# A decoder layer on one core: key high and low parts in one scores matmul for the first query tile, and head, z and routing work in another order

## The chip, the cores and the metric

One Trainium2 chip, one of its cores. The metric is the device time of one launch in microseconds (us). The engines are TensorE (PE; its weight loads are a stream of their own, PEld), VectorE (DVE), ScalarE (ACT), GpSimd (POOL) and SyncE (SP, which issues all DMAs here). Each runs its own instructions in order and waits on semaphores.

## The reference

The input x is 4 batches of 256 tokens of width 256, all float32. Three residual stages follow each other, each ended by a layer normalisation.

- Causal attention with 16 heads of width 128: for each batch and head, softmax(q k^T / sqrt(128) + mask) v, then the output projection, summed over heads.
- A sparse similarity: from the context (4 x 256 x 64) q and k by two 64 x 64 weights, sim = q k^T, the 76 largest of each row kept, a sigmoid of them made symmetric, and `(1 - gamma) * x + gamma * A`.
- A mixture of 32 experts (hidden 96): top 8 of the router's softmax, the lower four rerouted to the most similar of the upper four where that similarity is at least 0.5; `y += (silu(x Wg) * (x Wu)) Wd * weight` over all experts.

```
scores = einsum('bhse,bhme->bhsm', q, k) * scale          # 256 x 256 of each batch and head
scores = where(causal, -1e9, scores); pattern = softmax(scores)
z = einsum('bhsm,bhme->bhse', pattern, v); out = einsum('bhse,hde->bsd', z, W_O)
```

## The kernel before

**Precision.** A float32 matrix is held as a high part (the value rounded to fp32r, by a copy on ACT) and a low part (value minus high part, on DVE or POOL). A product is three matmuls into one PSUM region, high x high, high x low, low x high: the helper `three` (L1195 to L1199). So every product of the attention and of the experts shows in the profile as L1197, L1198, L1199.

**The attention** is a loop of 64 slots, called slots 0 to 63 below, on all engines (`for n in range(ITEMS)`: ACT L829, DVE L1113, PE L1406, POOL L651). Item n is a batch (n % 2) of a head (n % 4 // 2 of a pair of heads n // 4). In slot n PE does, in this order: `score(n)`, a "fill" (a product that makes q, k or v of the next heads, in banks bank_f0 and bank_f1 by turns), `turn_probs(n-1)` (L1331, three transposes of the normalised probabilities), at even n `project_out(n//2-2)` and at odd n a second fill, and `weigh_values(n-2)` (z, in bank_z). Extra jobs of the other two stages are put in at the places that the tables PE_EXTRA, ACT_EXTRA, DVE_EXTRA and POOL_EXTRA name; "start", "early", "mid" and "end" are places within a slot.

**The scores** of an item are two query tiles of 128. The first sees 128 keys (the causal mask hides the rest), the second 256. `score` (L1311) calls `three` twice: three matmuls with 128 moving columns, then three with 256, in 384 columns of a bank_s. `mask_and_min` (L928) on DVE reads each tile once (L933 for the first, L935 for the second), adds the mask, scales and finds the row minimum. `exponent` (L743, L747) on ACT waits for both tiles, `inverse_sum` (L938, L941) on DVE, `normalise` (L536, L541) on POOL, and then PE turns the result; `turned_hi_out` and `turned_rest` make its high and low parts.

**z.** `z_top(u)` (L755) on ACT copies bank_z when the items 2u and 2u+1 are weighed, `z_rest(u)` (L947) on DVE makes the low part, and `project_out(u)` on PE waits for it. Both stand at the start of slot 2u+4, ahead of `exponent` and `mask_and_min`. The low part of a fill, `fill_rest` (L911) on DVE, frees its bank for the fill after the next.

**Order.** Each engine's order is written out by hand; nothing plans it. `pieces_of_slot` (L315) says in which slot ACT makes the high part of a weight piece (`piece_hi`) and POOL its low part (`piece_lo`). `topk_steps` puts the steps of the 76 largest (L961 to L967) in DVE's gaps, TOPK_OF_SLOT says how many a slot has.

**Head, transition and tail.** In the head SP issues the first weights, x, and the context (L453 to L461), and ACT makes high parts in the order of L811 to L827. After slot 63 the experts run in blocks (`for n in range(3, NBLOCKS)`), the second half's normalisation and routing between them: POOL's `inverse_of` (L616 to L623) makes a reciprocal root that PE's `turn(2)` (L1267) depends on through ACT, DVE and POOL. The tail is L894 to L899 on ACT, L1183 to L1191 on DVE and the stores L497 to L503 on SP, which go out in the order batch 1, 0, 2, then the two tiles of batch 3.

## Time and profile before

| | |
|---|---|
| runs (3) | 528.25 us median, 527.92 to 529.31 |
| profiled execution | 528.89 us, its span 527.1 us |
| PE, PEld busy | 514.5 us (98%), 464.7 us (88%) |
| DVE, ACT, POOL busy | 351.4 (67%), 305.1 (58%), 340.5 (65%) |
| granted TensorE clock | 0.997 on the mean |
| attention slots 0 to 63 | 14.6 to about 312 us |
| experts | to 521.3 us, tail to 527.1 us |

A matmul's recorded span covers its latency, so matmuls overlap in the records and PE looks busy even where it takes longer than it must. What counts is the distance from one start to the next.

### The profile page before, as it was taken

How to read it: one execution, taken by the hardware profiler on the slowest of the kernel's cores; microseconds unless marked ns; L12 is line 12 of the kernel's file. 1: busy time of each engine (PE TensorE's matmuls, PEld its weight loads, DVE VectorE, ACT ScalarE, POOL GpSimd, SP SyncE). 2: the span in 40 equal slices, each digit the busy share in tenths (PEclk: the TensorE clock that was granted, in tenths of full speed). 3: DMA queues.
4: the chain of work that ended last, by engine and by line, in shares of the span. 5: the costliest groups of instructions: out<-in, count | busy, mean ns of one | idle time of the engine just before them, and what ended most of it. 6: DMA issues, size and time to landing. Idle time of an engine off the chain costs nothing. (4 is left out here: it accounts for less than half of the span.)

```text
span 527.1 us, 10443 instructions
## 1 busy us (share of the span) xinstructions
PE 514.5 (98%) x3436; PEld 464.7 (88%) x3436; DVE 351.4 (67%) x961; ACT 305.1 (58%) x746; POOL 340.5 (65%) x396
## 2 busy tenths in 40 slices
PE   7999999999999999999998999999999999999995
PEld 5899999899999999999988988788888888888895
DVE  2588778888877888878987536774535444444466
ACT  4977777768777776677766564673333333322225
POOL 4876777768677696776676654788935555623334
PEclk9999999999999999999999999999999999999998
DMA  8642122133222112211210053252044343321012
GB/s 192 211 162 60 31 72 61 35 107 100 58 66 71 61 52 61 71 46 48 70 33 21 12 180 106 75 176 71 20 147 130 92 124 101 93 65 60 31 46 86
DMA packets 27381, 43.46 MB, mean 82 GB/s; under 512 B 4160, under 2 KB 11968, under 8 KB 27328
## 3 DMA queue, kind: packets, MB, share of 16 engines
q1 hardware_dynamic: 27328, 42.79, 27.5%
q8 instruction: 28, 0.46, 0.3%
q14 instruction: 25, 0.20, 0.1%
HBM read 41.60 MB, written 1.18 MB: 81 GB/s over the span
## 5 line engine op out<-in xcount | busy, mean ns | idle before, releaser
L675 POOL TENSOR_TENSOR silu_c<-silu_g,cw 128x512 f32<-128x512 f32 (+1 forms) x52 | 63.6, 1223 | 87.1 <-ACT silu_g L857 55.4
L541 POOL TENSOR_SCALAR probs_n<-probs,inv_sum,zero 128x128 f32<-128x128 f32 (+1 forms) x128 | 63.8, 509 | 73.7 <-DVE inv_sum L941 72.5
L904 DVE TENSOR_TENSOR h_lo<-h_sb,h_hi 128x512 fp32r<-128x512 f32 (+1 forms) x52 | 59.6, 1146 | 71.3 <-ACT h_hi L865 71.2
L747 ACT ACTIVATE probs<-s_neg,row_min 128x128 f32<-128x128 f32 (+1 forms) x128 | 57.3, 448 | 79.9 <-DVE row_min L935 79.8
L904 DVE TENSOR_TENSOR qk_lo<-bank_f,qk_hi 128x512 fp32r<-128x512 f32 x64 | 44.1, 690 | 9.4 <-ACT qk_hi L716 9.3
L525 POOL TENSOR_TENSOR wf_lo<-wf_raw,wf_hi 128x768 fp32r<-128x768 f32 x24 | 49.3, 2054 | 0.3 <-ACT wf_hi L769 0.3
L857 ACT ACTIVATE silu_g<-bank_s 128x512 f32<-128x512 f32 (+1 forms) x26 | 14.7, 564 | 52.7 <-PE bank_s L1199 52.7
L525 POOL TENSOR_TENSOR v_lo<-v_raw,v_hi 128x512 fp32r<-128x512 f32 x32 | 41.3, 1290 | 3.4 <-ACT v_hi L728 3.3
L857 ACT ACTIVATE silu_g<-bank_f 128x512 f32<-128x512 f32 (+1 forms) x26 | 14.6, 563 | 48.3 <-PE bank_f L1199 48.3
L1197 PE MATMUL bank_a<-wo_hi,z_hi 128*128 128x256 f32 x128 | 38.5, 301 | 2.0 <-DVE z_lo L904 2.0
L865 ACT ACTIVATE h_hi<-h_sb 128x512 fp32r<-128x512 f32 (+1 forms) x52 | 30.8, 593 | 15.8 <-DVE h_sb L1150 15.8
L1197 PE MATMUL bank_f<-xt_hi,wf_hi 128*128 128x512 f32 (+1 forms) x104 | 39.6, 381 | 0.2 <-ACT silu_g L857 0.2
L1197 PE MATMUL bank_s<-xt_hi,wf_hi 128*128 128x512 f32 (+1 forms) x104 | 39.6, 380 | 0.0
L1198 PE MATMUL bank_f<-xt_lo,wf_hi 128*128 128x512 f32 (+1 forms) x104 | 39.2, 376 | 0.0
L1198 PE MATMUL bank_s<-xt_lo,wf_hi 128*128 128x512 f32 (+1 forms) x104 | 39.2, 376 | 0.0
L1199 PE MATMUL bank_s<-xt_hi,wf_lo 128*128 128x512 f32 (+1 forms) x104 | 39.1, 376 | 0.0
L1199 PE MATMUL bank_f<-xt_hi,wf_lo 128*128 128x512 f32 (+1 forms) x104 | 39.1, 376 | 0.0
L1197 PE MATMUL bank_s<-qk_hi 128*128 128x128 f32 (+1 forms) x128 | 38.7, 303 | 0.0
L1197 PE MATMUL bank_f<-wv_hi,xt_hi 128*128 128x256 f32 x128 | 37.2, 291 | 0.0
L716 ACT ACTIVATE qk_hi<-bank_f 128x512 fp32r<-128x512 f32 x64 | 37.1, 579 | 0.3 <-PE bank_f L1199 0.3
L904 DVE TENSOR_TENSOR pt_lo<-bank_t,pt_hi 128x384 fp32r<-128x384 f32 x64 | 35.2, 550 | 2.5 <-ACT pt_hi L753 2.5
L1199 PE MATMUL bank_a<-wo_hi,z_lo 128*128 128x256 f32 x128 | 36.0, 281 | 0.0
(234 smaller groups left out, 1886.8 us busy)
## 6 DMA issues: line engine op xcount, KB each, us to landing
wf_raw<-w_ffn SPq DMA_DIRECT2D x24, 384.0 KB, 3.9
cw<-combine_dram SPq DMA_DIRECT2D x29, 192.0 KB, 2.8
raw_b<-w_qk SPq DMA_DIRECT2D x16, 256.0 KB, 2.7
raw_v<-w_v SPq DMA_DIRECT2D x16, 256.0 KB, 2.6
raw_o<-w_o SPq DMA_DIRECT2D x32, 128.0 KB, 2.2
raw_a<-w_qk SPq DMA_DIRECT2D x15, 256.0 KB, 2.7
cw<-combine_dram SPq DMA_DIRECT2D x30, 128.0 KB, 2.9
cw<-combine_dram SPq DMA_DIRECT2D x33, 64.0 KB, 2.7
```

What stands on the lines that cost most here:

```text
L525: return pool.tensor_tensor(dst, src, hi.bitcast(F32), ALU.subtract)
L541: pool.tensor_scalar(dst[:, part], probs[:, part], inv_sum[:, j:j + 1], zero[:, 0:1], ALU.mult, ALU.add).then_inc(norm_done, 1)
L675: pool.tensor_tensor(silu_c[n % 2][:, part], silu_g[n % 2][:, part], cw[n % CW_BUFS][:, part], ALU.mult).then_inc(silu_c_done, 1)
L716: act.activation(fill_views(f)[0], bank_of(("fill", f)), ACT.Copy).then_inc(qk_hi_done, 1)
L747: act.activation(probs[:, part], s_neg[:, part], ACT.Exp, bias=row_min[:, j:j + 1], scale=-1.0, accum_out=row_sum[:, j:j + 1]).then_inc(ex ...
L857: act.activation(silu_g[n % 2][:, part], gate_up_banks[n % 2][0][:, part], ACT.Silu).then_inc(silu_done, 1)
L865: act.activation(hidden_views(n)[0], h_sb[n % 2][:, part], ACT.Copy).then_inc(h_hi_done, 1)
L904: return dve.tensor_tensor(dst, src, hi.bitcast(F32), ALU.subtract)
L1197: pe.matmul(dst, ah, bh, start=start, stop=False, skip_group_check=True)
L1198: pe.matmul(dst, ah, bl, start=False, stop=False, skip_group_check=True)
L1199: return pe.matmul(dst, al, bh, start=False, stop=stop, skip_group_check=True)
```

## The change

Six things change; the arithmetic is the same but for the order of additions in the first tile's scores.

1. **Scores.** q and k of a head lie in one tile `qk_split` with high and low parts side by side in a strided view. The first query tile's high part is multiplied with the keys' high and low parts in one matmul of 256 moving columns (two segments of 128), whose low half stands in columns 128 to 256 of bank_s; a matmul of 128 columns adds low x high. The second tile's three matmuls write columns 256 to 512. Five matmuls take the place of six.
2. **DVE** adds the mask to the low half first (`s_hl`, 128x128), then does the second tile, then the first tile with `s_hl` in the mask's place. `masked` still counts two.
3. **Order of ACT in a slot.** At even n >= 4 `exponent` stands behind `v_copy` or the first `fill_hi`; `z_top(u)` moves from the start of slot 2u+4 to near the end of slot 2u+3, ahead of that slot's weight pieces. DVE does the first `fill_rest` straight after `mask_and_min` where n % 4 == 2.
4. **Routing and normalisation steps** move by a slot or less (the tables), `is_best` goes from `best_of` to `move`, which moves to (56, "early"), adjacency 3 to (58, "mid"). On POOL the `inverse` steps of blocks 3 and 4 go ahead of `ffn_lo`.
5. **Head.** SP waits for x's first half ahead of the load of v, and for its second half ahead of the context's weights; ACT makes q0's high part ahead of v's.
6. **Tail.** DVE does `last_stats(3)` ahead of `last_inverse(2)` and `last_shift(2)`; ACT does `last_root(3)` ahead of `last_norm(2)`.

```diff
 DVE_EXTRA = {
...
-    (17, "end"): [("xt_lo", 1, 0)], (21, "end"): [("xt_lo", 1, 1)],
+    (18, "end"): [("xt_lo", 1, 0)],
+    (22, "end"): [("xt_lo", 1, 1)],
...
-    (38, "end"): [("shift", 0, 0)], (40, "end"): [("mix", 0)], (41, "end"): [("mix", 1), ("stats", 1, 0)],
-    (42, "mid"): [("symmetric", 2)], (43, "mid"): [("stats", 1, 1), ("moments", 1, 0)],
+    (38, "end"): [("shift", 0, 0)],
+    (41, "end"): [("mix", 0)],
+    (42, "mid"): [("symmetric", 2)],
+    (42, "end"): [("mix", 1), ("stats", 1, 0)],
+    (43, "end"): [("stats", 1, 1), ("moments", 1, 0)],
...
-    (55, "end"): [("best", 0), ("move", 0)], (57, "end"): [("symmetric", 3)], (58, "end"): [("taken", 0)], (59, "end"): [("prim", 0)],
+    (55, "end"): [("best", 0)],
+    (56, "early"): [("move", 0)],
+    (58, "mid"): [("symmetric", 3)],
...
 POOL_EXTRA: norm 0 and norm 1 from (38, "end"), (39, "end") to (39, "end"), (40, "end")
...
             load_piece("b", 0)
+            sp.wait_ge(in_xt[0], 16)
             load_piece("v", 0)
+            sp.wait_ge(in_xt[1], 16)
             sp.dma_start(wctx_raw[:], w_ctx).then_inc(in_wctx, 16)
...
+                if n in (3, 4):
+                    run(POOL_AFTER[n])
                 if n in SPLIT_BLOCK:
                     ffn_lo(SPLIT_BLOCK[n])
-                run(POOL_AFTER.get(n, ()))
+                if n not in (3, 4):
+                    run(POOL_AFTER.get(n, ()))
...
             piece_hi("b", 0)
+            fill_hi(HEAD_FILLS[0])
             piece_hi("v", 0)
-            fill_hi(HEAD_FILLS[0])
...
             for n in range(ITEMS):
                 first, second = fills_of_slot(n)
-                if n % 2 == 0 and n >= 4:
-                    z_top(n // 2 - 2)
-                exponent(n)
+                if n % 2 or n < 4:
+                    exponent(n)
                 if n % 4 == 0:
                     v_copy(n // 4, 0)
                 elif first:
                     fill_hi(first)
+                if n % 2 == 0 and n >= 4:
+                    exponent(n)
...
-                for k, q in pieces_of_slot(n):
-                    piece_hi(k, q)
+                if n % 2 == 0:
+                    pieces(n)
                 if n % 4 == 1:
                     v_copy(n // 4, 1)
                 elif second:
                     fill_hi(second)
+                if n % 2 and 3 <= n < ITEMS - 1:
+                    z_top(n // 2 - 1)
+                    pieces(n)
+                elif n % 2:
+                    pieces(n)
...
             last_norm(1)
             last_root(2)
+            last_root(3)
             last_norm(2)
-            last_root(3)
...
-                dve.tensor_tensor_reduce(out=s_neg[:, 0:P], in0=bank[:, 0:P], in1=mask[:, P:], scale=-SCALE,
+                dve.tensor_tensor(s_hl[:], bank[:, P:2 * P], mask[:, P:], ALU.add).then_inc(low_masked, 1)
+                dve.tensor_tensor_reduce(out=s_neg[:, P:], in0=bank[:, 2 * P:], in1=mask[:], scale=-SCALE,
+                                         scalar=3.0e38, op0=ALU.add, op1=ALU.min, accum_out=row_min[:, 1:2]).then_inc(masked, 1)
+                dve.wait_ge(low_masked, n + 1)
+                dve.tensor_tensor_reduce(out=s_neg[:, 0:P], in0=bank[:, 0:P], in1=s_hl[:], scale=-SCALE,
                                          scalar=3.0e38, op0=ALU.add, op1=ALU.min, accum_out=row_min[:, 0:1]).then_inc(masked, 1)
-                dve.tensor_tensor_reduce(out=s_neg[:, P:], in0=bank[:, P:3 * P], in1=mask[:], scale=-SCALE,
-                                         scalar=3.0e38, op0=ALU.add, op1=ALU.min, accum_out=row_min[:, 1:2]).then_inc(masked, 1)
...
+                first = fills_of_slot(n)[0]
+                if n % 4 == 2 and n >= 4 and first:
+                    fill_rest(first)
                 run(DVE_EXTRA.get((n, "early"), ()))
                 due = topk_steps(2)
                 inverse_sum(n)
                 due = topk_steps(1)
-                first = fills_of_slot(n)[0]
-                if n % 4 and first:
+                if (n % 2 or n == 2) and first:
                     fill_rest(first)
...
             last_add(3)
+            last_stats(3)
             last_inverse(2)
             last_shift(2)
-            last_stats(3)
...
-                for r in range(2):
-                    tok, keys = slice(off + r * P, off + (r + 1) * P), slice(off, off + (r + 1) * P)
-                    ins = three(bank[:, (0, P)[r]:(P, 3 * P)[r]], (hi[:, 0, tok], lo[:, 0, tok]),
-                                (hi[:, 1, keys], lo[:, 1, keys]), r == 0, r == 1)
-                ins.then_inc(scored, 1)
+                first, second, keys = slice(off, off + P), slice(off + P, off + 2 * P), slice(off, off + 2 * P)
+
+                pe.matmul(bank[:, 0:2 * P], hi[:, 0, first], qk_split[a][:, :, 1, first], start=True, stop=False, skip_group_check=True)
+                pe.matmul(bank[:, 0:P], lo[:, 0, first], hi[:, 1, first], start=False, stop=False, skip_group_check=True)
+                three(bank[:, 2 * P:], (hi[:, 0, second], lo[:, 0, second]), (hi[:, 1, keys], lo[:, 1, keys]), False, True).then_inc(scored, 1)
```

## Rows read from the trace of the kernel before

**Rows 1.** Stretches: us, then PE, PEld, DVE, ACT, POOL busy, clock, DMA.

```profile
14.60:308.00 293.40, 291.36 (x2124) 270.64 (x2123) 231.56 (x767) 212.49 (x578) 212.21 (x274) 1.00 0.23 67
```

**Rows 2.** PE's timeline, slot 42: start, length, what; matmuls of one scores job.

```profile
205.81 0.27 PE L1197 MATMUL bank_s<-qk_hi 128*128 128x128 f32 x1
...
206.14 0.34 PE L1197 MATMUL bank_s<-qk_hi 128*128 128x256 f32 x1
206.31 0.28 PE L1198 MATMUL bank_s<-qk_lo,qk_hi 128*128 128x256 f32 x1
206.43 0.28 PE L1199 MATMUL bank_s<-qk_hi,qk_lo 128*128 128x256 f32 x1
206.55 0.39 PE L1197 MATMUL bank_f<-xt_hi,wa_hi 128*128 128x512 f32 x1
```

**Rows 3.** Timeline of the weight loads of the same scores job.

```profile
205.75 0.19 PEld L1197 LDWEIGHTS bank_s<-qk_hi 128*128 128x128 f32 x1
205.86 0.19 PEld L1198 LDWEIGHTS bank_s<-qk_lo,qk_hi 128*128 128x128 f32 x1
```

**Rows 4.** DVE's groups by form, 15 to 308 us: busy, mean ns, idle before.

```profile
L933 DVE CUSTOM_DVE_ANT_0 s_neg<-bank_s,mask 128x128 f32<-128x128 f32 x63 | 17.9, 284 | 13.7 <-PE bank_s L1199 13.3
...
L1024 DVE TENSOR_TENSOR logits<-bank_f,logits_lo 128x128 f32<-128x128 f32 x1 | 0.3, 280 | 0.0
```

**Rows 5.** Slot 32: PE's first start, then ACT, POOL and PE, from three timelines.

```profile
160.14 0.27 PE L1197 MATMUL bank_s<-qk_hi 128*128 128x128 f32 x1
...
162.25 0.40 ACT L747 ACTIVATE probs<-s_neg,row_min 128x128 f32<-128x128 f32 x1 [1.31 <-DVE row_min L935]
...
163.85 0.98 POOL L541 TENSOR_SCALAR probs_n<-probs,inv_sum,zero 128x128 f32<-128x128 f32 x2 [2.16 <-DVE inv_sum L941]
...
166.83 0.49 PE L1331 MATMUL bank_t<-ident,probs_n 128*128 128x128 f32 x3
```

**Rows 6.** Waits of PE in total: us, times, longest.

```profile
PE bank_a L1197 <- DVE z_lo L904: 2.0, 3, 1.7
```

**Rows 7.** Timelines of DVE, then of PE, at slot 56, with idle before.

```profile
274.79 1.11 DVE L1056 TENSOR_REDUCE best<-cand 128x128 f32<-128x512 f32 x1
275.93 1.26 DVE L1059 TENSOR_TENSOR is_best<-cand,best 128x512 f32<-128x512 f32 x1
...
277.44 0.68 DVE L904 TENSOR_TENSOR z_lo<-bank_z,z_hi 128x512 fp32r<-128x512 f32 x1
...
278.18 0.39 PE L1197 MATMUL bank_a<-wo_hi,z_hi 128*128 128x256 f32 x1 [1.71 <-DVE z_lo L904]
```

**Rows 8.** Timelines of POOL, then of PE, after the attention.

```profile
324.15 1.85 POOL L525 TENSOR_TENSOR wf_lo<-wf_raw,wf_hi 128x768 fp32r<-128x768 f32 x1
...
337.07 0.63 PE L1267 MATMUL bank_a<-ident,xs 128*128 128x128 f32 x4 [0.79 <-DVE xs L1007]
...
339.78 0.39 PE L1197 MATMUL bank_t<-wf_hi,h_hi 128*128 128x256 f32 x1 [0.25 <-DVE h_lo L904]
```

**Rows 9.** Head: timelines of PE, ACT and DVE, with idle before.

```profile
11.67 0.50 PE L1197 MATMUL bank_f<-xt_hi,wb_hi 128*128 128x512 f32 x1 [1.24 <-DVE qk_lo L904]
...
13.17 0.63 ACT L705 ACTIVATE ctx_hl<-ctx_raw 128x512 fp32r<-128x512 f32 x1 [1.49 <-DMA ctx_raw<-ctx_t]
...
14.32 0.69 DVE L904 TENSOR_TENSOR qk_lo<-bank_f,qk_hi 128x512 fp32r<-128x512 f32 x1 [1.91 <-ACT qk_hi L716]
...
15.27 0.28 PE L1197 MATMUL bank_f<-wv_hi,xt_hi 128*128 128x256 f32 x1
```

**Rows 10.** DMA issues by line: count, KB each, median us from issue to landing.

```profile
ctx_raw<-ctx_t SPq DMA_DIRECT2D x2, 256.0 KB, 7.6
```

**Rows 11.** Tail: timelines of DVE, ACT and SP's queue.

```profile
522.33 0.74 DVE L1086 BATCH_NORM_STATS2 stats<-xs 128x6 f32<-128x256 f32 x2
...
522.45 1.09 ACT L891 ACTIVATE xs<-xs,shift,rstd 128x256 f32<-128x256 f32 x2 [0.43 <-DVE shift L1175]
...
524.40 0.85 SPq L503 DMA_DIRECT2D out<-xs  x2
```

More of the change, by code:

```diff
@@ L110 @@
-    (42, "mid"): [("symmetric", 2)], (43, "mid"): [("stats", 1, 1), ("moments", 1, 0)],
-    (44, "mid"): [("shift", 1, 0)], (44, "end"): [("norm", 0)],
-    (46, "mid"): [("turned_lo", 0)], (49, "end"): [("turned_lo", 1)], (50, "mid"): [("logits", 0)],
-    (50, "end"): [("top", 0)], (51, "end"): [("choose", 0)], (52, "end"): [("secondary", 0)], (53, "end"): [("sums", 0)], (54, "end"): [("inverse", 0)],
-    (55, "end"): [("best", 0), ("move", 0)], (57, "end"): [("symmetric", 3)], (58, "end"): [("taken", 0)], (59, "end"): [("prim", 0)],
@@ L115 @@
-    (COMBINE_SLOT, "mid"): [("combine", 0)]}
+    (1, "early"): [("proj_lo", 0)],
+    (2, "early"): [("proj_lo", 1)],
+    (3, "end"): [("gamma",)],
+    (5, "end"): [("proj_lo", 2)],
+    (9, "end"): [("proj_lo", 3)],
+    (18, "end"): [("xt_lo", 1, 0)],
+    (22, "end"): [("xt_lo", 1, 1)],
+    (30, "mid"): [("symmetric", 0)],
+    (34, "mid"): [("symmetric", 1)],
+    (35, "start"): [("add", 0)],
+    (35, "early"): [("add", 1)],
+    (36, "end"): [("stats", 0, 0)],
+    (37, "end"): [("stats", 0, 1), ("moments", 0, 0)],
@@ new lines @@
+    (38, "end"): [("shift", 0, 0)],
[3 more added lines that the diff above has]
+    (43, "end"): [("stats", 1, 1), ("moments", 1, 0)],
+    (44, "mid"): [("shift", 1, 0)],
+    (44, "end"): [("norm", 0)],
+    (46, "mid"): [("turned_lo", 0)],
+    (49, "end"): [("turned_lo", 1)],
+    (50, "mid"): [("logits", 0)],
+    (50, "end"): [("top", 0)],
+    (51, "end"): [("choose", 0)],
+    (52, "end"): [("secondary", 0)],
+    (53, "end"): [("sums", 0)],
@@ L122 @@
              48: [("last_add", 1)], 49: [("last_stats", 1)]}
-POOL_EXTRA = {(6, "end"): [("scale", 0)], (9, "end"): [("scale", 1)], (13, "end"): [("scale", 2)], (15, "end"): [("scale", 3)],
-              (37, "end"): [("inverse", 0, 0)], (43, "end"): [("inverse", 1, 0)], (38, "end"): [("norm", 0)], (39, "end"): [("norm", 1)],
-              (50, "end"): [("index", 0)], (53, "end"): [("mask", 0), ("exp", 0)], (54, "end"): [("weights", 0)],
-              (56, "end"): [("kept", 0), ("take", 0, 0)], (57, "end"): [("take", 0, 1)], (58, "end"): [("each", 0)], (59, "end"): [("combine", 0)]}
+POOL_EXTRA = {
+    (6, "end"): [("scale", 0)],
+    (9, "end"): [("scale", 1)],
+    (13, "end"): [("scale", 2)],
+    (15, "end"): [("scale", 3)],
+    (37, "end"): [("inverse", 0, 0)],
+    (39, "end"): [("norm", 0)],
+    (40, "end"): [("norm", 1)],
+    (43, "end"): [("inverse", 1, 0)],
+    (50, "end"): [("index", 0)],
+    (53, "end"): [("mask", 0), ("exp", 0)],
+    (54, "end"): [("weights", 0)],
+    (56, "end"): [("kept", 0), ("take", 0, 0)],
+    (57, "end"): [("take", 0, 1)],
+    (58, "end"): [("each", 0)],
+    (59, "end"): [("combine", 0)],
+}
 POOL_AFTER = {3: [("inverse", 0, 1)], 4: [("inverse", 1, 1)], 7: [("index", 1)], 8: [("mask", 1)], 9: [("exp", 1), ("weights", 1)], 10: [("kept", 1), ("take", 1, 0)],
```

44 lines of the change are left out of this document (32 added, 12 removed).

## The prediction

> **What bounds the kernel now.** I read the stretches first, then PE's timeline start by start, then PE's waits, and at last the other engines at the places of the change. In the slots PE is busy for 291.36 of 293.40 us, DVE for 231.56 [rows 1]. Busy PE alone proves little, since the records overlap. The starts show more: the three matmuls of a scores job with 128 columns fill 205.81 to 206.14, 0.11 us each, and those with 256 columns start at 206.31, 206.43 and the next job at 206.55, 0.12 us each [rows 2]. Half the columns cost nearly the same time. The loads of the weights go at the same pace, 205.75 and 205.86, 0.11 us apart [rows 3]. So a matmul of 128 columns here is paid by its weight load, one of 256 about equally by load and columns. The only waits of PE that the profile names in the slots are 2.0 us for z's low part [rows 6]; 1.24 us for a bank lie in the head [rows 9]. PE sets the pace, and what takes PE instructions away shows in the time, as long as nobody else becomes late.
>
> **Scores on PE.** The job now starts at 205.81 and the next begins at 206.55, 0.74 us for six matmuls [rows 2]. After the change two of the three 128-column matmuls become one of 256: two paces of 0.11 go, one of 0.12 comes, 0.10 us less. 64 items give 6.4 us. The rounding of the starts (0.01 us) leaves 5.8 to 7.0. The moving operand in two segments of 128 columns is in no row; its nearest is the 256-column matmul in one segment, 0.12 us. I take that, since both segments are contiguous and of 512 B, and keep as bounds 0.11 (the load alone) and 0.17 (206.14 to 206.31, the first 256-column matmul after one of 128 [rows 2]): with the latter the saving is 3.2 us.
>
> The Trainium skill (TensorE: Matmul & The Clock Gate, Back-to-back issue gap) gives for an isolated warm matmul N/2.4 + 2.5 ns, 56 ns at 128 columns and 109 at 256, by which two small ones and a large one cost the same and 64 merges save 0.2 us, an estimate from that page. The distance of 0.11 us for 128 columns [rows 2, 3] speaks against it here; its section on LDWEIGHTS (columns / 1.2, 107 ns for 128) agrees with the 0.11.
>
> **The added DVE work.** One addition of 128x128 from PSUM and SBUF. The same form is there once, the logits' sum: 280 ns; L933 on the same size 284 [rows 4]. In the timeline successive DVE records overlap by some 0.07 us, so 0.21 us each, 64 x 0.21 = 13.4 us, at most 0.28 each with no overlap, and no less than 0.2, since L933 of the same size is not shorter. The wait on low_masked is covered by the second tile's pass between. DVE is idle for 61.8 us of 293.4, which is 0.97 us a slot [rows 1]. It needs 0.21 more, and the slots get 0.10 shorter: 0.31 of 0.97. On the mean it is hidden. It costs where DVE is already late, below.
>
> **The chain of an item** gets longer. In slot 32 the exponent starts at 162.25, POOL ends the normalisation at 164.83, and PE turns at 166.83: 2.0 us of slack [rows 5]. The change takes 0.21 of it for the addition and 0.10 for the shorter slot. On even slots the exponent stands behind the copy of the first fill: PE ends that fill some 2.2 us after the slot's start (0.64 of scores, 12 matmuls at 0.12, 0.16 to land), the copy takes 0.5 us, so the exponent starts at 2.7 instead of 2.1 (162.25 against the slot's start at 160.14). That is 0.6 us, and where DVE's fill_rest and two top-k steps now stand ahead of the reciprocal, up to 0.5 more. 2.0 - 0.31 - 1.1 leaves 0.6 us: hidden. In return z_top no longer waits behind one or two copies of weight pieces in odd slots.
>
> **Waits for z's low part.** 2.0 us in three places, 1.71 of it in slot 56, where best, is_best and moved (274.79 to about 277.44) hold up z_rest [rows 6, 7]. is_best and moved (1.5 us) now come behind z_rest and the mask. z_rest ends 1.5 us earlier, less three slots of 0.31 us by which the busy DVE falls behind: about 1.1 us of the wait stay. What is late next is that slot's reciprocal, with is_best ahead of it: that delays it by 1.5 us more, against some 0.7 us of slack that I put there (an estimate from the 2.0 of slot 32 [rows 5] less what slot 56's DVE is late), so PE's turn of item 56 waits some 0.8 us. So 1.7 us become 1.9 there. The two smaller waits (2.0 less 1.71) are behind xt_lo, moved off the z slots: 0.3 us gone. In slots 42 to 48 DVE and ACT are near the edge (mix and stats moved into slot 42's end): I put 0.4 us of new waits there. Together +0.3 us, from -1.5 (all of the old ones vanish) to +3.
>
> **After the attention.** POOL's wf_lo takes 1.85 us ahead of the reciprocal root, and PE waits 0.79 us for what follows from it and 0.25 right after [rows 8]. With the order turned the root is done over 1 us earlier (it must still wait for DVE's moments), twice, so both waits go: -1.0 us. wf_lo is later by the same amount; its user is several blocks on. From 0 to -1.3.
>
> **Head.** PE waits 1.24 us for bank_f0, until ACT has done v's high part and then q0's [rows 9]. With q0 first that wait goes. But the gain is capped: the v fill at 15.27 needs q1's low part, which ends at 15.01 because ACT sits in its order before the context, landed at 13.15 [rows 9]. So 0.3 us come out, if the context lands as before. SP now issues v and the context later, after x's halves have landed, the context by an estimated 3 us (it landed 7.6 us after its issue on the median [rows 10], far more than its bytes need, so it was queued behind the other loads and most of the delay costs nothing). The landing may move by 0.8 us either way: -0.3 us, from -1.1 to +0.5; if all 3 us came through, +2.7. Queued behind SP's waits are v, wctx, the context and the later pieces; nobody needs those sooner than the context.
>
> **Tail.** last_stats(3), at 522.33 [rows 11], no longer stands behind a reciprocal and a shift, 0.24 us, and so batch 3's tiles come that much earlier. But last_norm(2), 1.09 us on ACT and started at 522.45 [rows 11], now waits for last_stats(3), last_inverse(2), last_shift(2) and last_root(3): start about 523.5, end 524.6. SP stores batch 2 ahead of batch 3's tiles, and its last two issues start at 524.40 and about 524.8 (0.85 us for both) [rows 11]; now they would be the second and third after 524.6, the last at 525.35. +0.5 us, between 0 and +0.8.
>
> **Sum.** -6.4 (scores) +0.3 (z and turns) -1.0 (POOL's order) -0.3 (head) +0.5 (tail) = -6.9 us on the profiled 528.89 (span 527.1 and 1.8 around it), that is 522.0. That execution was 0.64 us above the median of the three, so against 528.25 it is 521.3; I take 521.3.
>
> **Rivals.**
> - *DVE or ACT give back a part.* In slots 36 to 57 DVE carries the normalisation and routing steps, as the ones in slot 55 [rows 7], and 22 slots x 0.31 = 6.8 us of new need meet little room there. If half of it turns into waits of PE, 3.4 us are lost: 524.7. For it: the 1.71 us wait [rows 7]. Against: no other long wait of PE in 64 slots [rows 6].
> - *Slower.* The exponent's later place on the 30 even slots. From the point where the new delay exceeds the 2.0 us of slack [rows 5], each even slot stretches by the rest. Slower by over 1.6 us takes 8.5 / 30 = 0.28 us a slot, a delay of 2.3 us where I count 1.4. DVE 0.9 us late in every even slot would do it, for instance because fill_rest, now right behind the mask, waits for ACT with the top-k steps queued behind it. At 0.3 us: 530.3. Against it: DVE's 0.97 us idle a slot.
> - *The merge saves nothing on PE*, because columns count alone or the two segments read at half pace: 6.4 us fall away, 527.7. The 0.11 pace speaks against it [rows 2, 3].
> - *All stalls vanish too:* -6.9 -1.8 -0.8 (head) = 518.7.
>
> **Chances.** Forecast 0.60 (519.5 to 523); part given back 0.20 (523 to 526.5); merge saves nothing 0.05; slower 0.07; all stalls vanish 0.08. The range holding 8 in 10 leaves out slower, the nothing case and the edges: 518.3 to 525.0. A measurement of this kernel tells about 0.3% (1.6 us) from no change. Faster by more: 0.60 + 0.08 + 0.19 = 0.87; within it 0.06; slower 0.07.
>
> **What the profile after would show.** Five matmuls in a scores job and about 0.64 us from its first start to the next job's (right), over 0.70 (the two segments cost). The 128x128 addition at about 280 ns, DVE's idle in the slots down from 61.8 to some 42 us. PE's waits for z_lo near 1.5 us in all and new ones for probs_n in slot 57; none of over 0.3 us before slot 40. No wait of PE before L1267. In the tail L503's two stores right behind that of batch 2. The prediction is wrong if waits for probs_n or z_lo show in most slots, or if the distance between scores stays 0.74.

## The result and the profile after

The changed kernel took 524.89 us on the median of four runs (524.01 to 525.20), the kernel before 528.30 beside it: ratio 0.9923, 95% interval 0.9908 to 0.9938. That is faster, by 3.4 us on the medians, where 7 us were forecast; it lies at the top of the range (525.0), 0.1 us inside it. The profiled execution took 524.01 us with a span of 522.2, the lowest of the four; its granted clock was 0.998, the other three had 0.993 to 0.995 and spans 0.9 to 1.2 us longer.

The sum was made against the trace, so it is settled there first. Four marks on PE's timeline cut each span: the start of the first scores job, the start of the last (slot 63), the end of the last matmul, and the span's end.

| us | before | after | difference | forecast |
|---|---|---|---|---|
| to the first scores job | 14.58 | 13.42 | -1.16 | -0.3 |
| first to last scores job | 293.46 | 286.48 | -6.98 | -6.1 |
| to the last matmul's end | 213.29 | 215.87 | +2.58 | -1.0 |
| tail | 5.77 | 6.43 | +0.66 | +0.5 |
| span | 527.1 | 522.2 | -4.9 | -6.9 |

Three of the four stretches came out near the forecast or better. The third went the other way, by 3.6 us. PE's waits name the place. The rows are us in total, times, longest:

```profile
PE bank_a L1338 <- DVE xs L1076: 2.8, 1, 2.8
PE bank_f L1472 <- POOL mask L573: 2.3, 1, 2.3
PE bank_f L1268 <- DVE qk L971: 0.5, 1, 0.5
PE bank_t L1402 <- POOL probs_n L595: 0.3, 2, 0.2
...
PE bank_a L1268 <- DVE z_lo L971: 0.2, 1, 0.2
```

The wait for z's low part, 2.0 us in three places before [rows 6], is 0.2 in one. The 2.3 us for the mask lie at the start of both kernels. New is the first row: 2.8 us for DVE's normalisation, at the turn in block 6, where PE had waited 0.79 [rows 8].

The merge itself, in the stretch of slot 42 that answers to [rows 2] and [rows 3]. PE's timeline, then that of the weight loads (start, length, what):

```profile
199.64 0.33 PE L1389 MATMUL bank_s<-qk 128*128 128x256 f32 x1
199.81 0.22 PE L1390 MATMUL bank_s<-qk 128*128 128x128 f32 x1
199.87 0.33 PE L1268 MATMUL bank_s<-qk 128*128 128x256 f32 x1
200.04 0.28 PE L1269 MATMUL bank_s<-qk 128*128 128x256 f32 x1
200.16 0.28 PE L1270 MATMUL bank_s<-qk 128*128 128x256 f32 x1
200.28 0.40 PE L1268 MATMUL bank_f<-xt_hi,wa_hi 128*128 128x512 f32 x1
```

```profile
199.58 0.19 PEld L1389 LDWEIGHTS bank_s<-qk 128*128 128x128 f32 x1
199.69 0.19 PEld L1390 LDWEIGHTS bank_s<-qk 128*128 128x128 f32 x1
```

From 199.64 to 200.28 are 0.64 us, where it was 0.74. The starts within the job are uneven (0.17, 0.06, 0.17, 0.12 and 0.12 us apart), so the sum is what tells; the five loads go at 0.11 to 0.12 us each (199.58 and 199.69 are the first two), and in that sum the two segments cost nothing. The stretch of the slots and DVE's new group (before: [rows 1], [rows 4]; columns as there):

```profile
13.42:300.00 286.58, 285.28 (x2062) 263.53 (x2061) 237.00 (x830) 215.34 (x577) 212.53 (x273) 1.00 0.23 70
```

```profile
L1000 DVE TENSOR_TENSOR s_hl<-bank_s,mask 128x128 f32<-128x128 f32 x64 | 18.1, 284 | 9.7 <-PE bank_s L1270 9.5
```

DVE is idle for 49.6 us in the slots (286.58 less 237.00), from 61.8; some 42 were forecast. The new order by itself makes DVE less busy, 225.87 us in the slots of the run with everything but the merge (below), from 231.56. The addition takes 284 ns, as its nearest row had it.

Now the place of the loss. POOL's and DVE's timelines at the two reciprocal roots of blocks 3 and 4 (in brackets the idle time before, and what ended it):

```profile
317.77 1.02 POOL L677 TENSOR_TENSOR rstd<-var_eps,minus_half 128x4 f32<-128x4 f32 x1
318.77 1.83 POOL L579 TENSOR_TENSOR wf_lo<-wf_raw,wf_hi 128x768 fp32r<-128x768 f32 x1
...
327.48 1.01 POOL L677 TENSOR_TENSOR rstd<-var_eps,minus_half 128x4 f32<-128x4 f32 x1
328.46 1.80 POOL L579 TENSOR_TENSOR wf_lo<-wf_raw,wf_hi 128x768 fp32r<-128x768 f32 x1
```

```profile
318.83 1.79 DVE L1059 SCALAR_TENSOR_TENSOR shift<-mv,rstd 128x4 f32<-128x4 f32 x1 [0.75 <-POOL rstd L677]
...
328.53 1.75 DVE L1059 SCALAR_TENSOR_TENSOR shift<-mv,rstd 128x4 f32<-128x4 f32 x1 [1.00 <-POOL rstd L677]
330.32 0.73 DVE L1076 TENSOR_SCALAR xs<-xs,mv,rstd 128x256 f32<-128x256 f32 x2
```

The root is early, as meant. But DVE's shift, 4 elements a partition, takes 1.79 and 1.75 us, and each time it ends 0.02 us after wf_lo does (320.62 against 320.60, 330.28 against 330.26). In the kernel before, wf_lo stood ahead of the root, POOL was idle when the shift came, and the same instruction took 0.16:

```profile
327.91 0.16 DVE L990 SCALAR_TENSOR_TENSOR shift<-mv,rstd 128x4 f32<-128x4 f32 x1 [0.76 <-POOL rstd L623]
...
335.99 0.16 DVE L990 SCALAR_TENSOR_TENSOR shift<-mv,rstd 128x4 f32<-128x4 f32 x1 [1.00 <-POOL rstd L623]
```

So the theory to test: a DVE operation of this kind doesn't run beside POOL's wf_lo, it waits for its end. The main rival: the wait has another cause, in the inputs or in what comes before the FFN. The Trainium skill (SBUF — State Buffer, section "SBUF: two separate sides") states the theory as a rule: one pair of SBUF ports is shared by VectorE and GpSimd under an exclusive lock, taken by GpSimd's operations on one side and, on the other, by DVE's with two SBUF inputs or in a 2-port mode; whoever comes second waits for the whole instruction. The rows above agree with it, and I had not weighed it.

### The profile page after: what moved, and what is told of

The parts are those of the page before. It is cut to its first block and busy times, and to the rows that moved or that the text cites. A ratio compares the mean times of both kernels' runs of the same rounds, so it can differ in the third digit from the quotient of the medians.

```text
span 522.2 us, 10379 instructions
## 1 busy us (share of the span) xinstructions
PE 508.5 (97%) x3372; PEld 457.9 (88%) x3372; DVE 359.6 (69%) x1025; ACT 308.1 (59%) x746; POOL 340.7 (65%) x396
## 5 line engine op out<-in xcount | busy, mean ns | idle before, releaser
L971 DVE TENSOR_TENSOR qk<-bank_f,qk 128x512 fp32r<-128x512 f32 x64 | 44.2, 690 | 13.5 <-ACT qk L773 13.4
L773 ACT ACTIVATE qk<-bank_f 128x512 fp32r<-128x512 f32 x64 | 37.5, 586 | 19.8 <-PE bank_f L1270 19.7
L579 POOL TENSOR_TENSOR v_lo<-v_raw,v_hi 128x512 fp32r<-128x512 f32 x32 | 42.7, 1334 | 1.0 <-ACT v_hi L785 1.0
L1269 PE MATMUL bank_a<-wo_lo,z_hi 128*128 128x256 f32 x128 | 35.8, 280 | 0.0
```

Of the source, the lines that this page charges most:

```text
L579: return pool.tensor_tensor(dst, src, hi.bitcast(F32), ALU.subtract)
L773: act.activation(fill_views(f)[0], bank_of(("fill", f)), ACT.Copy).then_inc(qk_hi_done, 1)
L971: return dve.tensor_tensor(dst, src, hi.bitcast(F32), ALU.subtract)
L1269: pe.matmul(dst, ah, bl, start=False, stop=False, skip_group_check=True)
```

## The experiments

Medians in us, each beside the kernel before on the same chip, and the ratio with its 95% interval. "Slots" is the time from the first scores job to the last, "first" the start of the first, both from the trace of the run.

| run | median | before | ratio | first | slots |
|---|---|---|---|---|---|
| kernel after | 524.89 | 528.30 | 0.9923 [0.9908, 0.9938] | 13.42 | 286.48 |
| POOL's order back | 520.99 | 529.06 | 0.9853 [0.9836, 0.9869] | 12.48 | 286.63 |
| POOL's order alone | 531.98 | 529.06 | 1.0056 [1.0039, 1.0073] | 13.90 | 294.01 |
| POOL waits for shift | 524.45 | 529.06 | 0.9919 [0.9902, 0.9935] | 12.36 | 286.77 |
| POOL waits for norm | 521.59 | 528.12 | 0.9870 [0.9854, 0.9887] | 13.41 | 286.41 |
| merge alone | 529.45 | 529.06 | 1.0013 [1.0002, 1.0024] | 13.54 | 294.72 |
| merge, ACT's order | 526.25 | 528.12 | 0.9966 [0.9955, 0.9978] | 13.57 | 291.55 |
| merge, DVE's order | 537.70 | 528.12 | 1.0178 [1.0161, 1.0195] | 14.09 | 303.03 |
| all but the merge | 528.82 | 528.12 | 1.0025 [1.0014, 1.0037] | 12.38 | 291.52 |
| addition twice | 526.41 | 528.42 | 0.9963 [0.9951, 0.9974] | 13.04 | 289.07 |
| SP's waits alone | 527.53 | 528.42 | 0.9985 [0.9975, 0.9995] | 12.84 | 293.51 |
| ACT's q0 alone | 528.18 | 528.42 | 0.9998 [0.9983, 1.0014] | 13.29 | 293.40 |
| POOL and tail back | 520.17 | 528.42 | 0.9849 [0.9832, 0.9865] | 12.31 | 286.40 |

### POOL's order

**POOL's old order in the kernel after.**

```diff
-                if n in (3, 4):
-                    run(POOL_AFTER[n])
                 if n in SPLIT_BLOCK:
                     ffn_lo(SPLIT_BLOCK[n])
-                if n not in (3, 4):
-                    run(POOL_AFTER.get(n, ()))
+                run(POOL_AFTER.get(n, ()))
```

> The kernel after with one part undone: in blocks 3 and 4 POOL again does wf_lo ahead of the reciprocal root. Theory (a VectorE operation on SBUF alone is held while POOL works in SBUF beside it, so the new order makes DVE's shift of 128x4 last as long as wf_lo): the shift falls from 1.79 and 1.75 us to about 0.2, PE's wait before the turn in block 6 from 2.8 us to about 0.8, and the time by 2.0 to 2.8 us against the kernel after. Rival (the shift is late because its inputs, the root and the moments, are late, whatever POOL does beside it): the root comes still later in this order, so PE's wait stays at 2.8 us or grows, and the time is that of the kernel after or up to 1 us more.

520.99 us, ratio 0.9853. The line of the shift, from the view of one line (count: duration min/median/max in ns, first and last start), and PE's wait:

```profile
L1056 DVE SCALAR_TENSOR_TENSOR shift<-mv,rstd x4: 164/166/192, 185.9 to 327.0; 128x4 f32<-128x4 f32 x4
```

```profile
PE bank_a L1335 <- DVE xs L1073: 0.8, 1, 0.8
```

No shift takes over 0.19 us, and PE waits 0.8 again. From the last scores job to the last matmul it is 213.52 us, 2.35 less than in the kernel after, as the theory had it; the rival's wait of 2.8 or more is gone. The medians differ by more, 3.9 us. In this trace the first scores job starts 0.94 us earlier, in a head that the edit doesn't touch; the rest may be the clock of the executions that were not profiled, which is argued in the part on why the prediction was right or wrong.

**POOL's new order alone, in the kernel before.**

```diff
+                if n in (3, 4):
+                    run(POOL_AFTER[n])
                 if n in SPLIT_BLOCK:
                     ffn_lo(SPLIT_BLOCK[n])
-                run(POOL_AFTER.get(n, ()))
+                if n not in (3, 4):
+                    run(POOL_AFTER.get(n, ()))
```

> The kernel before with this one edit: in blocks 3 and 4 POOL does the reciprocal root ahead of wf_lo. My prediction gave it -1.0 us. Theory of the held shift: the shift grows from some 0.2 us to 1.7 or more twice, PE's waits ahead of the turn and of the next block grow from 1.0 us in all to 3 or more, and the time is 2 to 3 us above the kernel before. Rival (the wait in the kernel after comes from the changes before the FFN, which leave its order in another phase): within 0.5 us of the kernel before, or 1 us below.

531.98 against 529.06 us: one reordering, meant to save, costs 2.9 us by itself, inside the theory's 2 to 3. PE's wait is 2.8 us here too, so nothing ahead of the FFN (the experts' blocks) has to do with it, and the rival falls. The wait itself is 2.0 us longer than in the kernel before. In the profiled execution the clock is also at half from 338 to 342 us, behind the wait (0.74 and 0.50 in two stretches of 2 us), so not all of the loss is the wait's length.

**POOL waits for the shift.**

```diff
                 if n in (3, 4):
                     run(POOL_AFTER[n])
+                    pool.wait_ge(shift_done[n - 3], HALVES)
```

> The kernel after with one wait more: in blocks 3 and 4 POOL, done with the reciprocal root, waits for DVE's shift before it starts wf_lo, so the two no longer run beside each other; the root stays ahead. Theory: each shift takes about 0.2 us, PE's waits of 2.8 and 0.5 us fall to 0.3 or less in all, and the time is 2.5 to 3.4 us below the kernel after (521.5 to 522.4), 0.5 to 1.0 us below the kernel with POOL's old order. Rival 1 (the shift is long for a reason of its own): it stays at 1.8 us and the time is that of the kernel after. Rival 2 (the delay of wf_lo, some 0.5 us, holds up POOL's next silu product and through it PE): the wait moves to the next blocks and less than 1.5 us is gained.

524.45 us: no gain, where 3 were expected. My sentence that freeing the shift is enough was wrong, though not the lock. DVE's and POOL's timelines in block 4:

```profile
326.37 0.16 DVE L1060 SCALAR_TENSOR_TENSOR shift<-mv,rstd 128x4 f32<-128x4 f32 x1 [1.00 <-POOL rstd L677]
326.56 3.29 DVE L1077 TENSOR_SCALAR xs<-xs,mv,rstd 128x256 f32<-128x256 f32 x2
```

```profile
326.61 1.81 POOL L579 TENSOR_TENSOR wf_lo<-wf_raw,wf_hi 128x768 fp32r<-128x768 f32 x1 [0.28 <-DVE shift L1060]
328.38 1.32 POOL L729 TENSOR_TENSOR silu_c<-silu_g,cw 128x512 f32<-128x512 f32 x1
```

The shift is free at 0.16 us. The next two of DVE, the normalisations with one input in SBUF, now stand beside wf_lo and then silu_c, and take 3.29 us where the kernel after needs 0.73 (at 330.32, above). The victim moved on by one instruction; PE waits 2.7 us. The record of the first normalisation begins 0.05 us before wf_lo's, so the starts in the records don't tell which of the two holds the other.

The clock is in the same trace. Stretches of 2 us, with PE's busy time and the granted clock (third number from the end):

```profile
330.00:332.00 2.00, 2.00 (x8) 1.71 (x9) 2.00 (x1) 0.60 (x1) 1.53 (x1) 0.62 0.65 216
332.00:334.00 2.00, 2.00 (x9) 1.60 (x9) 0.68 (x2) 0.00 (x0) 0.00 (x0) 0.53 0.80 225
```

PE's timeline in it:

```profile
330.00 0.64 PE L1339 MATMUL bank_a<-ident,xs 128*128 128x128 f32 x4 [2.69 <-DVE xs L1077]
...
333.00 1.04 PE L1339 MATMUL bank_a<-ident,xs 128*128 128x128 f32 x4
```

After the wait the clock stands at half, the lower of its two levels (1.2 GHz), for some 3.5 us, and matmuls of 512 columns follow each other at 0.43 us (330.87, 331.29, 331.72) instead of 0.23. That costs about 1.1 us: from the turn of one tile to that of the next, 330.00 to 333.00, PE takes 3.00 us, and 1.86 in the kernel after (331.20 to 333.06), where the clock stayed at full speed.

**POOL waits for the normalisations too.** The wait above becomes, in block 4, one for both of DVE's normalisations:

```diff
-                    pool.wait_ge(shift_done[n - 3], HALVES)
+                    pool.wait_ge(*((shift_done[0], HALVES) if n == 3 else (normed_dve, HALVES)))
```

> The kernel after with one wait more on POOL: before wf_lo, in block 3 for DVE's shift and in block 4 for DVE's two normalisations too (in the run that waited for the shift alone, the shift took 0.17 us, but the two normalisations behind it took 2.01 and 1.36 us beside wf_lo, and PE waited 2.7 us all the same). Theory (any DVE operation of this kind is held while POOL's wf_lo runs): the normalisations take 0.41 us each, PE's wait before the turn falls to 0.5 us or less, and the time is 520.0 to 521.5, level with or up to 0.6 us below the kernel with POOL's old order (520.99). Rival (the wait comes from something the two shapes have in common besides the overlap, as a late ACT part of the normalisation): the wait stays above 1.5 us and the time above 522.5.

521.59 us, 0.1 above the window, ratio 0.9870. DVE's two normalisations take 0.73 us together and PE waits 0.2 for them:

```profile
PE bank_a L1359 <- DVE onehot L1107: 0.6, 1, 0.6
...
PE bank_a L1339 <- DVE xs L1077: 0.2, 1, 0.2
```

The overlap is shown as the cause: with the root early and wf_lo no longer beside DVE, the wait is all but gone. It doesn't beat POOL's old order (ratio 0.9853, the intervals overlap), since wf_lo, now later, brings a wait of 0.6 us for DVE's onehot in a later block.

### The merge and the order

**The merge and the addition alone**, every engine's order as before.

```diff
-                for r in range(2):
-                    tok, keys = slice(off + r * P, off + (r + 1) * P), slice(off, off + (r + 1) * P)
-                    ins = three(bank[:, (0, P)[r]:(P, 3 * P)[r]], (hi[:, 0, tok], lo[:, 0, tok]),
...
+                pe.matmul(bank[:, 0:2 * P], hi[:, 0, first], qk_split[a][:, :, 1, first], start=True, stop=False, skip_group_check=True)
+                pe.matmul(bank[:, 0:P], lo[:, 0, first], hi[:, 1, first], start=False, stop=False, skip_group_check=True)
...
+                dve.tensor_tensor(s_hl[:], bank[:, P:2 * P], mask[:, P:], ALU.add).then_inc(low_masked, 1)
```

> The kernel before with the merged matmul and VectorE's addition alone (one matmul of 256 columns in two segments for two of 128, s_hl, the masks' order), and no step in another order on any engine. By my sum: -6.4 us, less what the old waits for z's low part grow by, since DVE's chain is 0.3 us a slot later: 521.5 to 523.5. Rival (the merge needs the new order of the exponent, z_top and DVE's steps): the waits for z_lo and probs_n take 3 us or more in the slots and the time is 525 or above.

529.45 us, ratio 1.0013: nothing is gained, and my expectation missed by 6 us. The scores job is 0.10 us shorter here too, but the slots take 294.72 us against 293.46. PE's longest wait in sum, 5.2 us in six places:

```profile
PE bank_a L1201 <- DVE z_lo L906: 5.2, 6, 1.7
```

Slot 18 shows how; DVE's timeline, then PE's:

```profile
94.06 1.92 DVE L906 TENSOR_TENSOR xt_lo<-xt_raw,xt_hi 128x512 fp32r<-128x512 f32 x1 [0.72 <-ACT xt_hi L702]
95.90 0.68 DVE L906 TENSOR_TENSOR z_lo<-bank_z,z_hi 128x512 fp32r<-128x512 f32 x1
```

```profile
96.63 0.40 PE L1201 MATMUL bank_a<-wo_hi,z_hi 128*128 128x256 f32 x1 [1.06 <-DVE z_lo L906]
```

xt_lo, with two inputs in SBUF, takes 1.92 us where the kernel after gets it done in 0.79, and z_lo queues behind it. In the kernel before it took 1.32 us there, and PE waited 0.15 us. Its length is the overlap with POOL again. POOL does v_lo (93.44 to 94.73) and then this:

```profile
94.69 0.74 POOL L527 TENSOR_TENSOR wo_lo<-raw_o,wo_hi 128x256 fp32r<-128x256 f32 x1
```

xt_lo ends 0.55 us after wo_lo does, here (95.98 against 95.43), in slot 22 (115.41 against 114.86) and in slot 18 of the kernel before (97.72 against 97.17). Counted from the slot's start (93.05 here, 95.59 before), POOL begins wo_lo at 1.64 us, from 0.85, and DVE xt_lo at 1.01, from 0.81: POOL's work has moved later, over xt_lo. So part of the new waits is DVE held by POOL, not only DVE's queue; how much was not tried by itself.

**With ACT's order in the slots:**

```diff
-                if n % 2 == 0 and n >= 4:
-                    z_top(n // 2 - 2)
-                exponent(n)
+                if n % 2 or n < 4:
+                    exponent(n)
...
+                if n % 2 == 0 and n >= 4:
+                    exponent(n)
...
+                if n % 2 and 3 <= n < ITEMS - 1:
+                    z_top(n // 2 - 1)
```

> The merge and the addition, and of the new order only ACT's in the slots: z_top for the next even slot at the end of the odd one, the exponent of an even slot behind the first fill's copy. Tells which engine's order took away the 7.7 us of waits that the merge alone brought (slots 18, 22, 40, 42, 46, 48 and 56, most of them for z_lo). If z_lo is late because z_top on ACT is late: the waits of those slots go, 523 to 525 us. If z_lo is late because DVE has xt_lo, mix, stats and best ahead of it: the waits stay at 4 us or more in all, 526 to 529.5.

526.25 us: the second branch. The waits for z_lo are 4.3 us in four places, 2.4 of it in slot 56, where DVE does best, is_best and moved ahead of z_lo (DVE's timeline):

```profile
270.37 1.11 DVE L1070 TENSOR_REDUCE best<-cand 128x128 f32<-128x512 f32 x1
271.51 1.53 DVE L1073 TENSOR_TENSOR is_best<-cand,best 128x512 f32<-128x512 f32 x1
273.08 0.70 DVE L1079 SCALAR_TENSOR_TENSOR moved<-best,sec_w 128x128 f32<-128x128 f32 x1
273.70 0.68 DVE L916 TENSOR_TENSOR z_lo<-bank_z,z_hi 128x512 fp32r<-128x512 f32 x1
```

**With DVE's order in the slots** (the tables, is_best in `move`, the early fill_rest), ACT's as before:

```diff
+                if n % 4 == 2 and n >= 4 and first:
+                    fill_rest(first)
                 run(DVE_EXTRA.get((n, "early"), ()))
                 due = topk_steps(2)
                 inverse_sum(n)
```

> The merge and the addition, and of the new order only what DVE, POOL's normalisations and PE's adjacency job do in the slots (the tables of the slots, is_best moved behind z's low part, fill_rest right behind the mask in every fourth slot); ACT stays in its old order. The other half of the run with ACT's order: if DVE's steps ahead of z_lo made the waits of slots 18, 22, 40 to 48 and 56, they go here, 523 to 525 us; if ACT's late z_top made them, they stay, 526 us or more. If both are needed, neither run gets below 525.

537.70 us, 1.8% slower than before. By its size that is the second branch (526 or more), but neither had a kernel slower than before, and its waits lie in other places. From slot 7 on 24 slots are over 0.1 us longer than in the kernel after, and PE waits 3.0 us for probs_n, 2.9 for z_lo and 4.5 for qk (0.6 of this in the head). DVE, then POOL, then PE in slot 22, three timelines:

```profile
120.57 0.69 DVE L956 TENSOR_TENSOR qk<-bank_f,qk 128x512 fp32r<-128x512 f32 x1 [1.54 <-ACT qk L768]
```

```profile
122.28 0.98 POOL L593 TENSOR_SCALAR probs_n<-probs,inv_sum,zero 128x128 f32<-128x128 f32 x2 [3.53 <-DVE inv_sum L995]
```

```profile
123.32 0.55 PE L1387 MATMUL bank_t<-ident,probs_n 128*128 128x128 f32 x3 [0.62 <-POOL probs_n L593]
```

fill_rest stands right behind the mask and waits 1.54 us for ACT's copy, which in the old order comes behind the exponent; the reciprocal is queued behind it, POOL behind that, and PE last. In the kernel after the same instruction waits 0.60 us in slot 22, because ACT copies the fill first. The two halves of the order are one edit.

**Everything but the merge,** in the kernel after:

```diff
-                pe.matmul(bank[:, 0:2 * P], hi[:, 0, first], qk_split[a][:, :, 1, first], start=True, stop=False, skip_group_check=True)
...
+                for r in range(2):
...
-                dve.tensor_tensor(s_hl[:], bank[:, P:2 * P], mask[:, P:], ALU.add).then_inc(low_masked, 1)
```

> The kernel after with the merge undone: six matmuls a score job, no addition on DVE, and every step in the new order, POOL's too. It completes the square with the kernel before (529.06), the merge alone (529.45) and the kernel after (524.9). Theory (the merge saves 6.4 us on PE, and the new order is there to keep DVE's longer chain off PE's path): 524.9 + 6.4 less at most 1 us of waits that the shorter chain takes away: 530 to 531.5, slower than before, since POOL's new order costs 2.4 us. Rival (the order makes the gain by itself and the merge is worth little): 526 or less.

528.82 us, ratio 1.0025, 1.2 us below my window but on the side of the theory: not faster than before. Its slots take 291.52 us, those of the kernel after 286.48. So the merge is worth 5.0 us there, with the order in place, and less than nothing without it. The order by itself takes 1.9 us off the slots (291.52 from 293.46), the merge by itself adds 1.3 (294.72), and both together take 7.0 off: neither can be priced alone.

**The addition done twice** (once more into a tile that nobody reads, extra work):

```diff
+                dve.tensor_tensor(s_two[:], bank[:, P:2 * P], mask[:, P:], ALU.add)
                 dve.tensor_tensor(s_hl[:], bank[:, P:2 * P], mask[:, P:], ALU.add).then_inc(low_masked, 1)
```

> The kernel after with the added addition done twice in each slot, the first time into a tile that nobody reads: 0.21 us more on DVE a slot, 13.4 us in all, of 49.6 us that DVE is idle in the slots. By my prediction's account (hidden on the mean, a cost only where DVE is late already): 1 to 2 us in slots 44 and 56 to 60, where PE waits for DVE now. By what the merge alone showed (0.2 us a slot on DVE's chain brought 7.7 us of waits in the old order, all in slots with moved steps): 2 to 5 us, at slots 18, 22, 42 to 48 and 56 first. Rival (a chain with no slack left, every slot longer): 10 us or more.

526.41 us. The slots take 2.6 us more (289.07 against 286.48), by slots 46 (1.0 us of new wait), 44, 56 and 57. Slots 0 to 2 take 0.2 us more each, and slots 26 and 36 0.15 and 0.10; all others keep their length to within 0.06 us. By its size that is the second account (2 to 5 us), but nothing shows at slots 18 and 22, which it had first. DVE's chain has room for another 0.2 us nearly everywhere, and none in the first three slots and at the ends of the routing and normalisation steps.

### The head, and the best version

**SP's two waits alone in the kernel before:**

```diff
             load_piece("b", 0)
+            sp.wait_ge(in_xt[0], 16)
             load_piece("v", 0)
+            sp.wait_ge(in_xt[1], 16)
```

> The kernel before with SP's two waits alone (v's load after the first half of x has landed, the context's after the second). The first score job starts at 14.58, 13.90 and 13.54 us in the three traces with the old head, at 13.42, 12.48 and 12.36 in three with the new one: 1.25 us on the mean where I put 0.3. If it comes from the loads ahead (x's second half and b land 0.8 to 1.6 us sooner as v and the context no longer share the queues): start near 13.0 or before and 0.5 to 1.2 us off the time. If from ACT's order: start near 14 and no change.

527.53 against 528.42 us, ratio 0.9985, first scores job at 12.84. Both as the first branch had it.

**ACT's order in the head alone:**

```diff
-            piece_hi("v", 0)
             fill_hi(HEAD_FILLS[0])
+            piece_hi("v", 0)
```

> The kernel before with one edit: ACT does q0's high part ahead of v's. The other half of the head. If ACT's place behind v's landing made the 1.24 us wait: the wait goes, the first score job starts 0.3 to 1.2 us sooner than 14.0 and the time falls by as much. If x and b landing late sets the start: no change within 0.3 us.

Ratio 0.9998, no gain that can be told, though the trace's first job starts at 13.29. The wait of 1.24 us for the bank is gone, as the first branch had it; in its place PE waits 1.04 us for x's low part, earlier in the head. SP's waits alone show a gain (the interval ends at 0.9995); whether ACT's order adds something on top of them was not measured.

**POOL's order and the tail's both back,** the rest as in the kernel after:

```diff
             last_root(2)
-            last_root(3)
             last_norm(2)
+            last_root(3)
...
             last_add(3)
-            last_stats(3)
             last_inverse(2)
             last_shift(2)
+            last_stats(3)
```

> The kernel after with two parts undone: POOL's old order in blocks 3 and 4, and the old order of the tail (batch 2 stored ahead of batch 3's statistics). The first gave 520.99 by itself. In the kernel after, the last matmul ended 6.42 us before the span's end, in the one before 5.77. Theory: the tail falls back to 5.8 us, the time to 520.3 to 520.9, ratio to before near 0.985. Rival (the tail's length comes from how the two stores happened to land): the tail stays at 6.3 us or more and the time within 0.2 us of 521.

520.17 us, ratio 0.9849, 0.13 below the window. The tail is 5.77 us again, as in the kernel before. SP's queue in it, then in the kernel after:

```profile
512.76 2.08 SPq L553 DMA_DIRECT2D out<-xs  x3
515.30 0.85 SPq L557 DMA_DIRECT2D out<-xs  x2
```

```profile
516.31 3.04 SPq L553 DMA_DIRECT2D out<-xs  x3
519.39 0.97 SPq L557 DMA_DIRECT2D out<-xs  x2
```

The last matmul ends at 512.23 and 515.78: the last stores are issued 3.07 us behind it here and 3.61 us in the kernel after. Its median is the lowest of the study, 8.3 us below the kernel before beside it (1.5%), where the kernel after gains 0.8%. With POOL's order back alone the ratio was 0.9853, and the intervals overlap; what the tail adds shows in the traces, 5.77 us against 6.46.

## Why the prediction was right or wrong

The range held the time by 0.1 us, the forecast was 3.6 us off, and the rival whose time it came near (part given back, 524.7) had another place and another cause. That the range held is in part luck: one term came out 3.6 us worse than forecast, head and slots 0.9 us better each, and 1.5 us lie between profile and median. By the steps:

- **Scores on PE: right.** 0.10 us a job, 6.4 us in all, by the pace of the loads; the second segment costs nothing. By the isolated gap of the Trainium skill's page (TensorE: Matmul & The Clock Gate, section "Back-to-back issue gap") that I had set against it, next to nothing would have been saved; the 0.64 us job speaks against it for this kernel. The section itself says that the formula comes out too low where few columns are moved, because it leaves the weight load out, and that agrees with the 0.11 us here.
- **The added DVE work: right in price, too light in what it said of the cover.** 284 ns as forecast. But "on the mean it is hidden" was no argument: with the order as before, the same 0.2 us a slot turned into 7.7 us of lost time (294.72 less 293.46, plus the 6.4 saved). It was the reordering that hid it, and not in slots 0 to 2, which are 0.1 us longer than before instead of shorter. I had called that rival's place right (the steps of slots 36 to 57, with slots 18 and 22 besides) without seeing that the order was there for it.
- **The exponent's later place: right.** In slot 32 PE turns at 161.55, POOL has ended at 160.09: 1.46 us of slack from 2.0, where I put 0.6. The slower rival needed DVE held up by ACT in even slots; that is what the run with DVE's order alone does, at 537.7, by the very step that the rival named (fill_rest behind the mask).
- **Waits for z's low part: mis-sized, +0.3 forecast.** The slots took 6.98 us off and the scores 6.4 of it, so the rest came out at -0.6. The forecast kept 1.1 us of the wait for z's low part in slot 56, and none was left there (0.2 us are in slot 60); it put 0.8 us on the turn of item 56, and the turns of items 56 and 57 wait 0.3 us together. New is slot 44 (0.5 us for qk), near where I had put 0.4, with mix and stats moved.
- **After the attention: this step failed.** "With the order turned the root is done over 1 us earlier (it must still wait for DVE's moments), twice, so both waits go: -1.0 us." The root was early. But I asked only who uses wf_lo, not what runs beside it in its new place: DVE's shift, which it holds to its own end. The trace of before had the sign of it: the four shifts there took from 161 to 1182 ns, and the long one (192.45 to 193.63) ran beside POOL's v_lo (192.33 to 193.62). The two shifts took 1.6 us more each, and PE's wait went from 0.79 to 2.8. POOL's order undone gives 2.35 us back in the trace; alone it costs 2.9 us on the medians.
- **The rest of that stretch.** PE's start before bank_s at 374.62 is 0.51 us behind its pace, where it was 0.16 (the profile names 0.3 us of it, for h_sb). It is 0.49 to 0.51 in every trace with the merge but the one with the addition twice (0.15), and 0.15 to 0.16 in the five without the merge. Its cause was not tried.
- **Head: right in sign, mis-sized.** -0.3 was forecast. Over the traces with the old head the first scores job starts at 14.58, 13.90, 13.54, 13.57 and 14.09 (mean 13.94), over the seven with the new one at 12.31 to 13.42 (mean 12.77): -1.2. The step at fault is "if the context lands as before": it landed at about 10.9 us, not 13.15, although it was issued 2 us later (issue to landing 4.0 us on the median, from 7.6 [rows 10]). The run with SP's two waits alone has the early start too, at 12.84.
- **Tail: right.** +0.5 forecast, +0.66 measured, and back with the order undone.
- **Profile and median.** I carried the distance of the profiled execution from the median over. Before, it lay 0.64 us above the median; after, 0.88 below. The other three executions of the kernel after have a clock of 0.993 to 0.995 and are 0.9 to 1.2 us longer. In the runs where the profile shows a stretch at half clock behind a wait of 2.4 to 2.8 us (POOL waits for shift, POOL's order alone, merge with ACT's order), the mean clock is 0.993 to 0.996. So the wait may have cost those three executions another microsecond; no profile of them is here, so this is argued, not shown.

## What to carry to other kernels

When an instruction of POOL is moved, read which instructions of DVE stand beside its new place, and look in the trace of before for the spread of the durations of each: a line that takes 0.16 us at its shortest and 1.2 at its longest may be telling that something holds it. An addition that is hidden on the mean is hidden only where the order of each in-order engine leaves the slack at the right place; cost it slot by slot, and treat a reordering over two engines as one edit. And a wait on the bound engine of the length seen here (2.4 to 2.8 us) may cost more than itself, since in three of the six profiles that have one the clock fell behind it.

## What the runs showed of the hardware

- DVE's shift of 128x4 with two inputs in SBUF took 0.16 us with POOL idle and 1.79 beside POOL's wf_lo, with its end at wf_lo's. The normalisation, one input in SBUF, was held as well: 3.29 us for two that take 0.73. Not held were the statistics, one input in SBUF, and h_sb, one input in PSUM and one in SBUF. In the run with POOL's order back the four statistics took 1.39 us and h_sb 0.68, their usual lengths, beside two wf_lo; h_lo, two inputs in SBUF, took 1.45 us at either place for its usual 0.66 to 0.69: it began beside POOL's silu_c (321.80 to 323.13 at the first place) and ended 0.55 us after it. wf_lo, whose record begins while h_lo still runs, then took 2.30 us for its 1.83. So each engine held the other in turn. DVE's timeline, then POOL's:

```profile
322.23 1.45 DVE L968 TENSOR_TENSOR h_lo<-h_sb,h_hi 128x512 fp32r<-128x512 f32 x1 [0.25 <-ACT h_hi L929]
323.60 1.39 DVE L1045 BATCH_NORM_STATS2 stats<-xs 128x6 f32<-128x256 f32 x4
...
341.09 1.45 DVE L968 TENSOR_TENSOR h_lo<-h_sb,h_hi 128x512 fp32r<-128x512 f32 x1 [1.20 <-ACT h_hi L929]
342.46 0.68 DVE L1218 TENSOR_TENSOR h_sb<-bank_f,silu_c 128x512 f32<-128x512 f32 x1
```

```profile
323.09 2.30 POOL L579 TENSOR_TENSOR wf_lo<-wf_raw,wf_hi 128x768 fp32r<-128x768 f32 x1
...
341.95 2.30 POOL L579 TENSOR_TENSOR wf_lo<-wf_raw,wf_hi 128x768 fp32r<-128x768 f32 x1
```

  The Trainium skill's section named above (SBUF — State Buffer, "SBUF: two separate sides") has the shift's case as a rule, two SBUF inputs; for the normalisation it would take a 2-port mode, and no run here shows in which mode it ran.
- TensorE's clock fell to half for 3 to 4 us behind waits of 2.7 us (POOL waits for shift), 2.8 us (POOL's order alone: 0.74 in 338 to 340, 0.50 in 340 to 342) and 2.4 us (merge with ACT's order: 0.69 in 274 to 276, 0.50 in 276 to 278), but stayed at full speed behind one of 2.8 us in the profiles of all but the merge, of the addition twice and of the kernel after:

```profile
329.00:331.00 2.00, 0.00 (x0) 0.00 (x0) 1.96 (x3) 0.69 (x2) 1.26 (x1) 1.00 0.00 0
331.00:333.00 2.00, 1.80 (x10) 1.58 (x11) 0.61 (x2) 2.00 (x4) 0.98 (x1) 1.00 0.67 197
```

What decides between the two was not found.
